# Softmax weights and residual tiles transposed by DMA instead of TensorE, in an attention and FFN layer on eight cores

### What is the reference?

```python
q = x @ q_w.T                       # x (16384, 1024), 16 heads of 64
k, v = split(x @ kv_w.T)            # one K head and one V head, 64 wide
attn = softmax(q @ k.T * 64**-0.5)  # within windows of 256 rows, per head
x = layernorm(x + (attn @ v) @ proj_w.T + proj_b)
h = silu(x @ wg.T) * (x @ wu.T)     # weights int8 / 127, hidden 3072
x = layernorm(x + h @ wd.T)
```

### What was edited?

The transposes of the weights of all units, and those of the normalized residual tiles of chunks 2 to 4, become transposing DMAs from SyncE. The bias is loaded once and added by VectorE. The loads of chunk 1's residual rows are issued in the middle of the first stage. The normalization follows the row maximum directly in the order; `tb_sb` has two buffers instead of three; ScalarE's exponentials wait until the transpose has read the buffer.

```diff
-NTB = 3
+NTB = 2
+X0_AFTER = (12, 14, 16, 18)
+BIAS_AFTER = (24, 25, 28, 30)
 class Attn: def slot(self):
-            if 0 <= k - 2 < NU:
-                put("AT", u - 2)
             if k < NU:
                 put("S", u, 5)
             if k >= 4 and k % 2 == 0:
                 put("AV", u - 4)
             if k < NU:
                 put("softmax", u, 5)
             if 0 <= k - 1 < NU:
-                self.due = u - 1
+                put("norm", u - 1)
+                put("ATD", u - 1)
 def project(c, t):
-        later(TR, lambda: between.append(("x2T", c, t, next_bank() if c == 0 else 7)))
+        if c == 0:
+            later(TR, lambda: between.append(("x2T", c, t, next_bank())))
+        else:
+            later(TR, lambda: put("x2D", c, t))
 tensor_program: AV
-                    t.wait_ge(free[7], got(("AT", u + 1), 7))
+                    for uu in (u, u + 1):
+                        t.wait_ge(d_at[uu % NAT], at_loads(uu))
 vector_program
+                elif kind == "bias":
+                    v.wait_ge(d_x0[proj_rb(c, ti)], 16 * x0_n[c, ti])
+                    v.tensor_tensor(r, r, brep_sb[:, :], ALU.add).then_inc(s_bias, 1)
 scalar_program: softmax
+                    if u >= NE:
+                        s.wait_ge(d_at[(u - NE) % NAT], at_loads(u - NE))
 scalar_program: G
+                    if gm >= NTB:
+                        s.wait_ge(free[pair[old] + 1], got(old, pair[old] + 1))
 gpsimd_program
+            g.dma_start(brep_sb[:, :], brep_d[:, :]).then_inc(d_brep, 16)
-                elif kind == "bias":
-                    g.wait_ge(d_x0[rb], 16 * x0_n[c, ti])
-                    g.dma_start(rb_sb[:, rb, :], brep_d[:, :],
-                                accum_op=ALU.add).then_inc(d_bias[rb], 16)
 sync_program
+                elif kind == "ATD":
+                    y.wait_ge(s_norm, u + 1)
+                    if u >= NAT:
+                        old = (u - NAT) // 2 * 2
+                        y.wait_ge(full[4], got(("AV", old), 4))
+                    y.dma_start_transpose(
+                        at_sb[:, u % NAT, :, :, :, :].rearrange("p h a b w -> p (h a b) w"),
+                        e_sb[:, u % NE, :, :].rearrange("p x w -> p (x w)")
+                    ).then_inc(d_at[u % NAT], 16)
+                elif kind == "x2D":
+                    y.wait_ge(s_out, out_n["LN1", c, ti])
...
+                    y.dma_start_transpose(
+                        xbuf((c + 1) % 2)[:, :, ti * 128:(ti + 1) * 128],
+                        x2s_sb[:, x2_slot(c, ti), :]).then_inc(d_x2, 16)
```

More of the change, by code:

```diff
@@ L107, in __init__ @@
         def __init__(self, c):
-            self.u0, self.k, self.due = NU * c, 0, None
+            self.c, self.u0, self.k = c, NU * c, 0
         def done(self):
@@ L157, in make_order @@
         put("wgu", gm)
-    for t in range(NTC):
-        put("x0", 0, t)
-        put("bias", 0, t)
     put("wd", 0)
@@ L175, in inputs @@
                 yield
+                if n in X0_AFTER:
+                    put("x0", 0, X0_AFTER.index(n))
+                if n in BIAS_AFTER:
+                    put("bias", 0, BIAS_AFTER.index(n))
                 if n in PROJ_AFTER:
@@ L186, in chunk @@
                 put("x0", c + 1, (m - 8) // 2)
-            if m in (12, 14):
-                put("bias", c + 1, (m - 12) // 2)
+            if m in (14, 16):
+                put("bias", c + 1, (m - 14) // 2)
             if m in (17, 20):
@@ L202, in project @@
         later(OUT, lambda: put("out1", c, t))
-        later(TR, lambda: between.append(("x2T", c, t, next_bank() if c == 0 else 7)))
+        if c == 0:
+            later(TR, lambda: between.append(("x2T", c, t, next_bank())))
+        else:
+            later(TR, lambda: put("x2D", c, t))
         if c > 0 and t < 2:
-            later(2, lambda: put("x0", c, t + 2))
-            later(7, lambda: put("bias", c, t + 2))
+            later(5, lambda: put("x0", c, t + 2))
+            later(14, lambda: put("bias", c, t + 2))
     att = Attn(0)
@@ L213, in make_order @@
             att.slot()
-            att.settle()
             due += 2 if att.k < NU else 1
@@ L231, in make_order @@
             tick()
-            if beat % 3 == 1:
-                att.settle()
         assert att.done()
@@ L269, in psum_of @@
         return (step[3] + step[4],) if step[5] == 0 else ()
-    if kind in ("VT", "AT"):
+    if kind == "VT":
         return (7,)
@@ L286, in use_of @@
     kind = step[0]
-    if kind in ("KV", "VT", "S", "AT", "AV"):
+    if kind in ("KV", "VT", "S", "AV"):
         return (kind, step[1])
@@ L329, in build_program @@
         x2s_sb = sb("x2s", [128, NX2, DM], BF16)
+        brep_sb = sb("brep_sb", [128, DM], F32)
         tb_sb = sb("tb", [128, NTB, CT], F32)
         e_sb = sb("eb", [128, NE, 4, WIN], BF16)
-        at_sb = sb("at", [128, NAT, 4, WIN], BF16)
+        at_sb = sb("at", [128, NAT, 2, 2, 2, 128], BF16)
         identB = sb("identB", [128, 128], BF16)
@@ L369, in build_program @@
         s_khi = sem("khi")
+        s_bias = sem("bias")
         s_max, s_recip, s_norm = sem("rowmax"), sem("recip"), sem("norm")
@@ L375, in build_program @@
         d_x = [[sem("x0a"), sem("x0b")], [sem("x1")], [sem("x2")], [sem("x3")]]
-        d_wkv = sem("dwkv")
+        d_wkv, d_brep = sem("dwkv"), sem("dbrep")
         d_wq = [sem(f"dwq{j}") for j in range(NPAIR)]
@@ L381, in build_program @@
         d_x0 = [sem(f"dx0{r}") for r in range(NRB)]
-        d_bias = [sem(f"dbias{r}") for r in range(NRB)]
         d_st = [sem(f"dst{r}") for r in range(NRB)]
+        d_at = [sem(f"dat{r}") for r in range(NAT)]
+        d_x2 = sem("dx2")
         d_last = [sem(f"dlast{n}") for n in range(2)]
@@ L388, in got, with at_loads @@
             return turn[use, b] + 1
+        def at_loads(u):
+            return 16 * sum(1 for v in range(u + 1) if v % NAT == u % NAT)
         def x0_loads(c, t):
@@ L510, in tensor_program @@
                                 mm.then_inc(full[b + h], 1)
[L511 to L523, removed]
                 elif kind == "AV":
@@ L535, in tensor_program @@
                                     bank(4)[h * 64:(h + 1) * 64, half * 256:(half + 1) * 256],
-                                    vt_sb[:, 2 * w + cc, :], at_sb[:, uu % NAT, 2 * h + cc, :],
+                                    vt_sb[:, 2 * w + cc, :], at_sb[:, uu % NAT, h, :, cc, :],
                                     start=cc == 0, stop=cc == 1, tile_position=(0, h * 64))
@@ L573, in tensor_program @@
                     a = 0 if kind == "G" else 1
-                    if m == 0 and a == 0:
+                    if m == 0 and a == 0 and c == 0:
                         xb = qbank["x2T", c, NTC - 1]
                         t.wait_ge(free[xb], got(("x2T", c, NTC - 1), xb))
+                    elif m == 0 and a == 0:
+                        t.wait_ge(d_x2, 16 * c * NTC)
                     if a == 0:
@@ L681, in vector_program @@
                     mul.then_inc(s_norm, 1)
[L682 to L688, removed]
                 elif kind == "ln1":
                     _, c, ti, b = step
-                    v.wait_ge(d_bias[proj_rb(c, ti)], 16 * x0_n[c, ti])
+                    v.wait_ge(s_bias, NTC * c + ti + 1)
                     ln_head("LN1", c, ti, b, ("proj", c, ti), proj_rb(c, ti),
                             rb_sb[:, proj_rb(c, ti), :], 1.0)
+                elif kind == "bias":
+                    _, c, ti = step
+                    if (c, ti) == (0, 0):
+                        v.wait_ge(d_brep, 16)
+                    r = rb_sb[:, proj_rb(c, ti), :]
+                    v.wait_ge(d_x0[proj_rb(c, ti)], 16 * x0_n[c, ti])
+                    v.tensor_tensor(r, r, brep_sb[:, :], ALU.add).then_inc(s_bias, 1)
                 elif kind == "out1":
@@ L817, in scalar_program @@
                     s.wait_ge(full[b], got(("GU", c, m), b))
+                    if gm >= NTB:
+                        old = ("GU", (gm - NTB) // HC, (gm - NTB) % HC)
+                        s.wait_ge(free[pair[old] + 1], got(old, pair[old] + 1))
                     s.activation(tb_sb[:, gm % NTB, :], bank(b)[:, 0:CT], AF.Tanh,
@@ L894, in gpsimd_program @@
                                 wd_d[:, 8 * h:8 * h + 8, :]).then_inc(d_wd[h], 16)
-                elif kind == "bias":
-                    _, c, ti = step
-                    rb = proj_rb(c, ti)
-                    g.wait_ge(d_x0[rb], 16 * x0_n[c, ti])
-                    g.dma_start(rb_sb[:, rb, :], brep_d[:, :],
-                                accum_op=ALU.add).then_inc(d_bias[rb], 16)
                 elif kind == "ln1":
@@ L913, in sync_program @@
                     if c == 0 and ti == 0:
-                        y.wait_ge(d_x[2][0], 16)
+                        y.wait_ge(d_x[1][0], 16)
                     elif c > 0:
@@ L920, in sync_program @@
                                 xtm_d[row0:row0 + 128, :]).then_inc(d_x0[proj_rb(c, ti)], 16)
+                elif kind == "ATD":
```

(11 more changed lines are left out.)

### What does the profiler show before the change?

How to read it: one execution, slowest core, us unless ns; L and a number is a source line. 1 busy time by engine, 2 the same in 40 slices (tenths; PEclk the granted TensorE clock), 3 DMA queues, 4 the chain that set the end, 5 groups by cost and what they waited for, 6 DMA issues and landing times.

```text
span 733.2 us, 12074 instructions; the slowest of 8 cores (731.6 to 733.2 us)
## 1 busy us (share of the span) xinstructions
PE 709.6 (97%) x4094; PEld 338.9 (46%) x4094; DVE 398.4 (54%) x817; ACT 252.0 (34%) x735; POOL 101.8 (14%) x204
## 2 busy tenths in 40 slices
PE   6999989999999999999999999999999999999996
PEld 3444434444444444444444444444444444444442
DVE  0677754777775234777684325877672324434223
ACT  1455643454443122545451213454441212111012
POOL 6002001112011011112111101111110102111000
PEclk9999999999999999999999999999999999999999
DMA  8999903335355004547155015346243105444011
GB/s 119 168 188 290 315 30 144 125 129 159 105 145 145 29 30 144 173 143 174 59 144 144 30 57 194 132 128 180 89 139 90 59 29 201 144 146 141 1 58 57
DMA packets 23674, 91.21 MB, mean 124 GB/s; under 512 B 2624, under 2 KB 2624, under 8 KB 22592
## 3 DMA queue, kind: packets, MB, share of 16 engines
q0 software_dynamic: 18864, 73.67, 36.7%
q1 hardware_dynamic: 4608, 16.52, 6.3%
q10 hardware_dynamic: 144, 0.26, 0.1%
HBM read 62.39 MB, written 8.39 MB: 97 GB/s over the span
## 4 chain that ended last, share of the span: by engine, by line
PE 86%; DVE 5%; DMA 3%; issue 3%; ACT 1%; POOL 1%; DVEq 0%; ACTq 0%; POOLq 0%
PE ps L427 46%; PE ps L600 21%; PE ps L551 8%; PE ps L519 4%; DMA xb<-xfc 3%; PE ps L503 2%; PE ps L534 2%; DVE nm L666 2%; PE ps L611 1%; PE ps L564 1%; DVE rb L628 1%; DVE eb L678 1%; ACT eb L796 1%; POOL hbuf L858 1%; PE ps L461 0%
## 5 line engine op out<-in xcount | busy, mean ns | idle before, releaser
L427 PE MATMUL ps<-xb,wgu_sb 128*128 128x512 bf16 x1536 | 341.0, 379 | 0.1
L427 PEld LDWEIGHTS ps<-xb,wgu_sb 128*128 128x128 bf16 x1536 | 146.0, 98 | 180.1 <-issue 11.0
L796 ACT ACTIVATE eb<-ps,nm 128x256 bf16<-128x256 f32 x256 | 118.0, 473 | 138.6 <-DVE nm L666 138.6
L600 PE MATMUL ps<-wdres,hbuf 128*128 128x512 bf16 x720 | 159.0, 379 | 0.0
L709 DVE SCALAR_TENSOR_TENSOR tb<-tb,ps 128x512 f32<-128x512 f32 x96 | 65.8, 685 | 87.6 <-ACT tb L818 87.5
L600 PEld LDWEIGHTS ps<-wdres,hbuf 128*128 128x128 bf16 x720 | 69.7, 98 | 82.0 <-issue 0.6
L777 ACT ACTIVATE x2s<-rb,ln 128x1024 bf16<-128x1024 f32 x31 | 35.6, 1149 | 161.3 <-DVE ln L633 161.3
L818 ACT ACTIVATE tb<-ps 128x512 f32<-128x512 f32 x96 | 57.2, 600 | 98.3 <-PE ps L427 97.8
L885 POOL DMA_DIRECT2D wgu_sb<-wgu x96 | 53.2, 559 | 238.6 <-PE ps L427 234.9
L714 DVE SCALAR_TENSOR_TENSOR hbuf<-tb,ps 128x512 bf16<-128x512 f32 x96 | 66.0, 688 | 25.4 <-PE ps L427 20.1
L666 DVE TENSOR_REDUCE nm<-ps 128x4 f32<-128x1024 f32 x64 | 77.8, 1215 | 2.8 <-PE ps L503 2.7
(11 more groups left out here) (79 smaller groups left out, 359.6 us busy)
## 6 DMA issues: line engine op xcount, KB each, us to landing
wgu_sb<-wgu POOLq DMA_DIRECT2D x96, 512.0 KB, 3.5
rb<-xtm SPq DMA_DIRECT2D x16, 512.0 KB, 7.0
rb<-brep POOLq DMA_DIRECT2D x16, 512.0 KB, 6.6
y<-rb SPq DMA_DIRECT2D x15, 512.0 KB, 2.6
wdres<-wd POOLq DMA_DIRECT2D x3, 2048.0 KB, 16.6
hbuf<-wq POOLq DMA_DIRECT2D x8, 256.0 KB, 15.5
wpsb<-wp POOLq DMA_DIRECT2D x2, 1024.0 KB, 41.1
xb<-xfc POOLq DMA_DIRECT2D x2, 512.0 KB, 9.3
```

The costliest lines, as they stand in the source:

```text
L427: last = t.matmul(out, lhs, rhs, start=i == 0, stop=i == len(pieces) - 1, tile_position=tpos)
L600: mm = t.matmul(bank(b + n)[:, 0:512], H_v[:, k, ti * 128:(ti + 1) * 128], wd_sb[:, k, n * 512:(n + 1) * 512], start=k == 0, stop=k == HC - 1)
L796: ex = s.activation(e_sb[:, u % NE, x, :], bank(b + h)[:, wt * 256:(wt + 1) * 256], AF.Exp, bias=nm_sb[:, u % 4, x:x + 1], accum_out=sums_ ...
```

### What were the times without the change?

| | |
|---|---|
| median of 3 runs | 735.24 us (734.78 to 736.94) |
| profiled execution, its own time | 734.82 us |
| its span (cores 731.6 to 733.2) | 733.2 us |
| TensorE matmuls busy | 709.6 us, 97% |
| VectorE busy | 398.4 us, 54% |
| ScalarE busy | 252.0 us, 34% |
| GpSimd busy | 101.8 us, 14% |
| granted TensorE clock, mean of this core | 0.999 of full speed |

### What happened to the run time?

New time over old: 1.0203, so slower.

The changed kernel takes 750.39 us (749.64 to 750.85) against 735.01 us for the kernel before beside it. The ratio is 1.0203, 95% interval 1.0183 to 1.0222: slower.

The account below looks back on a forecast made before the run. The prediction took TensorE to bound the kernel nearly everywhere: 735 us, minus 34 us of transposes leaving TensorE, plus 12 us given back in the first stage, made 713 us, between 694 and 745.

Parts of the forecast that it names:

- less than 6 that fit, and 1.5 over: First stage: of 9.2 us in two slots, less than 6 remain for a transfer, which overruns by about 1.5 us.
- TensorE bounds the kernel, and 34 us leave its queue: Whole kernel: TensorE is the limit nearly everywhere; moving transposes of 64 units and 12 residual tiles saves 34 us.
- in the chunk stages a transfer has 9 us and fits: Chunk stages: two slots last 12.7 us, normalization takes 3, so a transposing DMA has some 9 us and should fit.
- the first stage gives back 12 us, 1.5 in each of eight pairs of units: First stage, DMA engines full: each transfer overruns by about 1.5 us in eight pairs of units, 12 us lost.
- The way to the other side: First stage: transposes take about 11 us, eight pairs wait 5 us each, 741 us; chance of slower by over 0.3%: 0.23.

### Why was the prediction wrong?

The forecast was 713 us, faster, with a range of 694 to 745. The kernel took 750.4 us.

**Main cause.** The first two transposing DMAs ran against the bulk loads of the first stage and landed 38.2 and 48.3 us after their issue, the second one held up behind the first, where the forecast allowed about 7.5 (less than 6 that fit, and 1.5 over). TensorE stood for them through most of 37 to 80 us. With the sixteen units of the first stage put back on TensorE alone, and all else as changed, the kernel took 716.2 us and was faster than before. The whole loss is thus in those sixteen transposes.

**Right: TensorE bounds the kernel, and 34 us leave its queue.** The forecast took 0.45 us for each of 64 units and 0.46 for each of 12 residual tiles. Behind the first stage 48 units and all 12 tiles moved: 48 x 0.45 + 12 x 0.46 = 27.1 us. The trace shows 26.2 us less from the first gate product to the end. In TensorE's queue the prices of the chain's rows held.

**Right: in the chunk stages a transfer has 9 us and fits.** It landed after 3.2 us at the median, and from the first gate product on TensorE waited for no transpose directly and 4.9 us for exponentials, against 1.7 before, when it also waited 3.2 us for normalized weights to transpose.

**Wrong: the first stage gives back 12 us, 1.5 in each of eight pairs of units.** This is the term that failed. Against the kernel with first-stage transposes on TensorE, the first gate product came 40.1 us later (163.1 against 123.0), though 16 x 0.45 = 7.2 us had left TensorE: 47.3 us given back. Up to there TensorE waited 30.7 us for exponentials and 14.1 for transposed weights, 44.8 in all; with those transposes on TensorE it waited 0.8 us for exponentials and 1.8 for normalized weights. Most of the rest is matmuls at a lower clock: those that make Q in the first stage, and the projections, took 1.7 us more each. It wasn't spread over eight pairs either: two waits, of 28.7 and 11.5 us, are nearly all, and once the bulk was through the pairs ran almost freely.

**Why the term was mis-sized.** The forecast had no row for a transposing DMA and set its overrun at 1.5 us without one; its other way took half the 21.4 us of a residual load with twice the bytes. But in the full stretch the engines didn't share by bytes. A transpose is 1,056 packets of about 0.25 KB, and while those of the first one passed, in 32.7 us, 1,062 bulk packets of 5.6 KB on average passed too. Before the change the packets on SyncE's queue averaged 3.6 KB, so a plain load of twice the bytes needed far fewer turns. Cutting the bulk loads into eight pieces without changing their bytes brought the landing of the first transpose from 38.2 to 15.2 us, and its own packets from 32.7 to 9.3, which scaling by bytes can't explain. Alternation one for one isn't the whole account: during the second transpose 1,063 small packets passed beside 522 bulk packets, and it took 14.2 us of its own. Why is open.

**The way to the other side** that the forecast named, half of the plain load's time, eight waits of 5 us, 741 us, had the right place and sign. It was too short by the same error.

**Why shorter packets didn't save the time.** With the bulk in eight pieces the kernel took 742.3 us, not the 705 to 730 expected. The first four transposes still took 7.1 to 9.3 us each, one after another, while the DMA engines were full, and TensorE wants two of them each 9.2 us. The waits became shorter but went on to about 100 us, 28.1 us in all, and matmuls at a lower clock in between cost 7.8 us in two groups of the first stage. This account is read from its trace; no run held the clock apart from the waits.

### What carries over to other kernels?

Before moving a transpose from TensorE to DMA, look at what else the DMA engines carry at that moment, and count packets, not bytes: against long bulk packets the first transpose here, a thousand small ones, was served at one small packet per bulk packet. (The second got two for one, so take that as the bad case and not as a law.) Transposes on one queue also wait for each other. Where the engines have room it came cheap (26 us gained in three chunk stages); where they are full, keep the transpose on TensorE. A median latency over the whole run (3.2 us) hides the one stretch that decides.

### What did the runs show of the hardware?

- A transposing DMA of 128x1024 bf16 is 1,056 packets. It landed 3.2 us after its issue with room on the engines. Next to bulk packets of 5.6 KB on average the first one took 38.2 us, 32.7 of them for its own packets; with the bulk packets half and an eighth as long, 28.4 and 15.2 us.
- The second transposing instruction, issued into the full queue, held SyncE itself for 28.3 us, against 1.22 at the median, so the third wasn't issued before 59.4 us (tile view: 1217/1218/28262 ns).
- The Trainium skill, page "Advanced Engine Details and Errata", section "X-Bar Transpose (TRN2)", says that transposing DMAs on this chip are as fast as regular ones. Here that didn't hold: a plain store of 512 KB, twice the bytes, landed after 2.6 us, and a plain load of 512 KB after about 22 us in the full stretch, partly behind other loads.
- SyncE's queue and GpSimd's passed 437 and 450 packets in the same 19 us, and 0.11 and 3.18 MB, so a queue's share of bytes followed the length of its packets. Plain loads did the same: with the first-stage transposes on TensorE, the two queues passed 364 and 365 packets from 50 to 66 us.
- TensorE's granted clock had a mean of 0.63 from 31 to 80 us, in which it stood idle for 28.7 and 11.5 us; that is between its two levels of 1.2 and 2.4 GHz. With the bulk in eight pieces, and so many short waits instead of two long ones, it was 0.80 from 50 to 65 us, and the matmuls of two groups took 424 and 436 ns over the whole stage instead of 380.
